# Layer norm's row scaling shared between the scalar and the vector engine, with new stage orders

### What does this kernel compute?

```python
x = _layernorm(x + _L0_gnn_ref(x, adj, q, k, v))     # tanh/exp attention masked by adj
x = _layernorm(x + _L1_gnn_ref(x, adj, Wi, ...))     # elu, sigmoid edges, aggregation
x = _layernorm(x + _L2_gnn_ref(x, adj, weight, bias))# Chebyshev convolution, K = 3
x = _layernorm(x + _L3_gnn_ref(x, adj, adj, ..., 5)) # gated recurrent unit, 5 steps

def _layernorm(x, axis=-1, eps=1e-5):
    m = jnp.mean(x, axis=axis, keepdims=True)
    v = jnp.var(x, axis=axis, keepdims=True)
    return (x - m) / jnp.sqrt(v + eps)
```

### What does the change do?

Stage `norm` on ACT scales tiles 0 and 1 only. A new stage `norm` in DVE's list scales tiles 2 and 3, as a `tensor_scalar` with multiply and add, and raises a semaphore of its own, `normed_late`. PE's transposes after a norm go through the new helper `turn_rows`, which waits for `normed` before tile 0 and for `normed_late` before tile 2. The store of the output and ACT's copy in `x3` wait for both. Two waits for `normed` go, in POOL's `x1` and DVE's `x3`. The lists of all four engines are new throughout, not only around the norms: PE takes `x1.3` later and `x2.0` ahead of `x2.1`, the steps of the recurrent layer come in another order between slots, and a round's list ends at `m3.0` where it ended at `r3.1`. The lists are shown in extracts.

```diff
@@ the orders, here the stretch of each engine around the first norms and x1 @@
 ORDER = {
     "tensor": """
...
-        rh4.3- query.1 scores01.0 t4.3- query.2 x0.3 scores01.1 scores23.0 scores23.1 query.3 scores01.2 mix.0 scores01.3
-        scores23.2 mix.1 scores23.3 mix.2 x1.0 mix.3 x1.1 xh.0 xh.1 gates.0 x1.2 edges.0 gates.1 xh.2 x1.3 edges.1 agg.0 xh.3
-        gates.2 sums1.0 edges.2 gates.3 self.0 agg.1 sums1.1 edges.3 out1.0 agg.2 self.1 sums1.2 agg.3 self.2 out1.1 sums1.3
-        self.3 out1.2 out1.3 x2.1 x2.0 cheb01.1 x2.2 cheb01.0 cheb01.2 x2.3 cheb23.1 cheb23.0 cheb01.3 cheb23.2 cheb23.3 lap1.1
...
+        x0.2 query.1 scores01.0 query.2 t4.3- scores01.1 scores23.0 x0.3 scores23.1 scores01.2 query.3 mix.0 scores01.3
+        scores23.2 mix.1 scores23.3 mix.2 x1.0 mix.3 x1.1 xh.0 xh.1 gates.0 x1.2 edges.0 gates.1 xh.2 edges.1 agg.0 gates.2 x1.3
+        sums1.0 xh.3 edges.2 self.0 agg.1 gates.3 edges.3 sums1.1 agg.2 self.1 out1.0 sums1.2 agg.3 self.2 out1.1 sums1.3 self.3
+        out1.2 x2.0 out1.3 x2.1 cheb01.0 cheb01.1 x2.2 cheb23.0 cheb23.1 x2.3 cheb01.2 cheb01.3 cheb23.2 cheb23.3 lap1.1 lap1.3
...
     """,
     "vector": """
...
-        scores23.0 scores01.1 query.3 scores23.1 sums0.0 scores01.2 scores23.2 spread0.0 sums0.1 scores01.3 spread0.1 scores23.3
-        sums0.2 spread0.2 x1.0 sums0.3 x1.1 xh.0 spread0.3 xh.1 x1.2 edges.0 xh.2 x1.3 edges.1 xh.3 sums1.0 edges.2 self.0
...
+        scores23.0 scores01.1 norm3.0- query.3 scores23.1 sums0.0 scores01.2 scores01.3 norm3.1- spread0.0 scores23.2 norm3.2-
+        sums0.1 norm0.0 spread0.1 scores23.3 sums0.2 norm3.3- spread0.2 norm0.1 x1.0 sums0.3 x1.1 xh.0 norm0.2 xh.1 spread0.3
...
     """,
@@ -269,7 +271,7 @@
         residual = sems("residual")
         var_ready = sems("var_ready")
         vector_done = sems("vector_done")
-        normed = sems("normed")
+        normed, normed_late = sems("normed"), sems("normed_late")
         stats_ready = sems("stats_ready")
         lap_sum = sems("lap_sum", PAIRS)
         cheb_out = sems("cheb_out", PAIRS)
@@ -320,6 +322,7 @@
                         sp.dma_start(xin[s][:, :, :], xg[(r + 1) * SLOTS + s]).then_inc(loaded[s], 16)
                 for s in range(SLOTS):
                     sp.wait_ge(normed[s], NORMS * (r + 1))
+                    sp.wait_ge(normed_late[s], NORMS * (r + 1))
                     sp.dma_start(og[r * SLOTS + s], X[s]).then_inc(stored[s], 16)
             for s in range(SLOTS):
                 sp.wait_ge(stored[s], 16 * (ROUNDS + 1))
@@ -366,7 +369,6 @@
 
             def stage_x1(s, r):
 
-                pool.wait_ge(normed[s], NORMS * r + 1)
                 pool.wait_ge(turned[s], TURNS * r + TURNED["x1"])
                 nc.gpsimd.tensor_tensor(X[s], X[s],
                                         bm_rows[:, :].unsqueeze(1).to_broadcast([P, TILES, D]), ALU.add).then_inc(pool_done[s], 1)
@@ -437,7 +439,7 @@
             def norm(s, r, layer):
 
                 act.wait_ge(pool_done[s], POOLS * r + POOL[f"shift{layer}"])
-                for t in range(TILES):
+                for t in range(TILES // 2):
                     last = nc.scalar.activation(X[s][:, t, :], X[s][:, t, :], ACT.Identity,
                                                 scale=rstd[s][:, t:t + 1], bias=shift[s][:, t:t + 1])
                 last.then_inc(normed[s], 1)
@@ -527,6 +529,7 @@
             def stage_x3(s, r):
                 i, o = s // 2, s % 2
                 act.wait_ge(normed[s], NORMS * r + 3)
+                act.wait_ge(normed_late[s], NORMS * r + 3)
                 nc.scalar.copy(nh_hi[i][:, :, o, :], X[s]).then_inc(nh_hi_ready[s], 1)
                 act.wait_ge(turned[s], TURNS * r + TURNED["x3"])
                 nc.scalar.copy(xT_hi[s][:, :], psB[s][:, :]).then_inc(xT_hi_ready[s], 1)
@@ -674,6 +677,14 @@
                     last = nc.vector.bn_aggr(out=mv[s][:, t, :], in_=stat[s][:, t, :])
                 last.then_inc(var_ready[s], 1)
 
+            def norm(s, r, layer):
+
+                dve.wait_ge(pool_done[s], POOLS * r + POOL[f"shift{layer}"])
+                for t in range(TILES // 2, TILES):
+                    last = nc.vector.tensor_scalar(X[s][:, t, :], X[s][:, t, :], rstd[s][:, t:t + 1], shift[s][:, t:t + 1],
+                                                   ALU.mult, ALU.add)
+                last.then_inc(normed_late[s], 1)
+
             def stage_x0(s, r):
                 dve.wait_ge(copied[s], COPIES * r + COPIED["x0"])
                 lo_part(xT_lo[s][:, :], psA[s][:, :], xT_hi[s][:, :]).then_inc(xT_lo_ready[s], 1)
@@ -795,7 +806,6 @@
 
             def stage_x3(s, r):
                 i, o = s // 2, s % 2
-                dve.wait_ge(normed[s], NORMS * r + 3)
                 dve.wait_ge(nh_hi_ready[s], NHS * r + NH["x3"])
                 lo_part(nh_lo[i][:, :, o, :], X[s], nh_hi[i][:, :, o, :]).then_inc(nh_lo_ready[s], 1)
 
@@ -836,6 +846,7 @@
                       "cheb23": stage_cheb23, "lap1": stage_lap1, "lap_lo": stage_lap_lo, "lap2": stage_lap2, "x3": stage_x3, "last": stage_last}
             for n in range(NORMS):
                 stages[f"spread{n}"] = lambda s, r, n=n: spread(s, r, n)
+                stages[f"norm{n}"] = lambda s, r, n=n: norm(s, r, n)
             stages["spread2"] = spread2
             for k in range(STEPS):
                 stages[f"m{k}"] = lambda s, r, k=k: stage_m(s, r, k)
@@ -932,9 +943,17 @@
                         last = nc.tensor.matmul(dst, E[s][:, t, n * P:(n + 1) * P], xv[s][:, t, :], start=(t == 0), stop=(t == TILES - 1))
                 last.then_inc(product[s], 1)
 
+            def turn_rows(s, r, count, dst):
+
+                pe.wait_ge(normed[s], NORMS * r + count)
+                for t in range(TILES):
+                    if t == TILES // 2:
+                        pe.wait_ge(normed_late[s], NORMS * r + count)
+                    last = nc.tensor.transpose(dst[:, t * P:(t + 1) * P], X[s][:, t, :], ident[:, :])
+                last.then_inc(turned[s], 1)
+
             def stage_x1(s, r):
-                pe.wait_ge(normed[s], NORMS * r + 1)
-                transpose_tiles(psA[s], lambda t: X[s][:, t, :]).then_inc(turned[s], 1)
+                turn_rows(s, r, 1, psA[s])
 
             def stage_xh(s, r):
                 pe.wait_ge(xT_lo_ready[s], XTS * r + XT["x1"])
@@ -976,8 +995,7 @@
                 last.then_inc(product[s], 1)
 
             def stage_x2(s, r):
-                pe.wait_ge(normed[s], NORMS * r + 2)
-                transpose_tiles(psA[s], lambda t: X[s][:, t, :]).then_inc(turned[s], 1)
+                turn_rows(s, r, 2, psA[s])
 
             def cheb(s, r, tiles):
                 for t in tiles:
@@ -1020,8 +1038,7 @@
 
             def stage_x3(s, r):
                 keep_warm("x3", s)
-                pe.wait_ge(normed[s], NORMS * r + 3)
-                transpose_tiles(psB[s], lambda t: X[s][:, t, :]).then_inc(turned[s], 1)
+                turn_rows(s, r, 3, psB[s])
 
             def stage_m(s, r, k, exact):
```

More of the change, by code:

```diff
@@ L38 @@
     "tensor": """
-        m3.3- t3.0- rh3.2- uh3.3- v3.1- rh3.1- r3.3- m4.0- uh4.0- v3.3- t3.1- t3.2- r4.0- rh3.3- m4.1- v4.0- uh4.1- r4.1- rh4.0-
-        m4.2- uh4.2- v4.1- t4.0- t3.3- r4.2- x0.0 rh4.1- v4.2- m4.3- rh4.2- t4.1- uh4.3- r4.3- x0.1 v4.3- t4.2- query.0 x0.2
-        rh4.3- query.1 scores01.0 t4.3- query.2 x0.3 scores01.1 scores23.0 scores23.1 query.3 scores01.2 mix.0 scores01.3
-        scores23.2 mix.1 scores23.3 mix.2 x1.0 mix.3 x1.1 xh.0 xh.1 gates.0 x1.2 edges.0 gates.1 xh.2 x1.3 edges.1 agg.0 xh.3
@@ L43 @@
-        gates.2 sums1.0 edges.2 gates.3 self.0 agg.1 sums1.1 edges.3 out1.0 agg.2 self.1 sums1.2 agg.3 self.2 out1.1 sums1.3
-        self.3 out1.2 out1.3 x2.1 x2.0 cheb01.1 x2.2 cheb01.0 cheb01.2 x2.3 cheb23.1 cheb23.0 cheb01.3 cheb23.2 cheb23.3 lap1.1
-        lap1.3 lap2.1 lap2.3 x3.0 m0.0 x3.1 uh0.0 m0.1 uh0.1 x3.2 r0.0 m0.2 r0.1 uh0.2 x3.3 v0.0 v0.1 r0.2 rh0.0 m0.3 rh0.1 v0.2
-        uh0.3 r0.3 t0.0 t0.1 rh0.2 v0.3 m1.0 m1.1 t0.2 rh0.3 uh1.1 r1.1 uh1.0 r1.0 v1.1 m1.2 t0.3 rh1.1 v1.0 rh1.0 uh1.2 r1.2
@@ L47 @@
-        t1.1 m1.3 t1.0 v1.2 uh1.3 r1.3 rh1.2 m2.1 v1.3 m2.0 rh1.3 t1.2 uh2.1 uh2.0 r2.0 m2.2 uh2.2 t1.3 r2.1 r2.2 v2.0 rh2.0
-        v2.1 m2.3 rh2.1 t2.0 v2.2 rh2.2 uh2.3 r2.3 m3.0 uh3.0 t2.2 v2.3 r3.0 t2.1 v3.0 rh2.3 m3.2 m3.1 uh3.2 t2.3 r3.2 uh3.1
-        rh3.0 v3.2 r3.1
+        uh2.3- r2.3- uh3.0- r3.0- rh2.1- v2.3- m3.2- t2.1- rh2.3- v3.0- m3.1- rh3.0- uh3.1- uh3.2- r3.1- r3.2- t2.3- v3.1- v3.2-
+        t3.0- rh3.1- m3.3- m4.0- rh3.2- uh4.0- t3.1- r4.0- uh3.3- r3.3- m4.1- v4.0- v3.3- t3.2- rh4.0- rh3.3- uh4.1- m4.2-
@@ new lines @@
+        uh4.2- r4.1- t4.0- t3.3- r4.2- v4.1- v4.2- rh4.1- m4.3- rh4.2- t4.1- uh4.3- r4.3- x0.0 v4.3- t4.2- x0.1 query.0 rh4.3-
+        x0.2 query.1 scores01.0 query.2 t4.3- scores01.1 scores23.0 x0.3 scores23.1 scores01.2 query.3 mix.0 scores01.3
```

(47 more changed lines are left out.)

### What does the profiler show before the change?

How to read it: one execution, slowest core, us unless ns; L and a number is a source line. 1 busy time by engine, 2 the same in 40 slices (tenths; PEclk the granted TensorE clock), 3 DMA queues, 4 the chain that set the end, 5 groups by cost and what they waited for, 6 DMA issues and landing times.

```text
span 1900.2 us, 26991 instructions
## 1 busy us (share of the span) xinstructions
PE 1785.6 (94%) x9515; PEld 1444.5 (76%) x9515; DVE 1334.3 (70%) x3022; ACT 1442.9 (76%) x2913; POOL 1104.3 (58%) x1169
## 2 busy tenths in 40 slices
PE   2999998999989999999998999989999999999997
PEld 2778887778867788678885888858887688877886
DVE  6776577765787657776578766877567766777656
ACT  1867788588875879668896788967879667896777
POOL 2355664466554664746647467465664556745666
PEclk6999999999999999999999999999999999999998
DMA  2000001000010000000000000100001000000000
GB/s 73 23 1 1 1 1 45 1 1 1 7 40 1 1 1 13 33 1 1 1 17 29 1 1 1 45 1 1 1 1 46 1 1 1 1 23 1 1 1 23
DMA packets 13481, 20.97 MB, mean 11 GB/s; under 512 B 2720, under 2 KB 5024, under 8 KB 13216
## 3 DMA queue, kind: packets, MB, share of 16 engines
q1 hardware_dynamic: 10768, 18.68, 2.9%
q10 hardware_dynamic: 2576, 0.53, 0.2%
HBM read 10.82 MB, written 8.39 MB: 10 GB/s over the span
## 4 chain that ended last, share of the span: by engine, by line
PE 77%; ACT 15%; DVE 6%; issue 1%; POOL 1%; DMA 0%; SPq 0%; ACTq 0%; DVEq 0%; POOLq 0%
PE psA L1032 8%; PE psA L1033 7%; PE psA L856 5%; PE psB L861 5%; PE psB L863 5%; PE psB L862 5%; PE psA L959 5%; ACT X L441 4%; PE psA L861 3%; PE psA L863 3%; PE psA L862 3%; ACT E L462 2%; ACT E L459 2%; ACT E L490 2%; PE psA L1067 2%; PE psB L1056 2%
## 5 line engine op out<-in xcount | busy, mean ns | idle before, releaser
L394 POOL TENSOR_TENSOR xT_lo<-E,xT_hi 128x512 fp32r<-128x512 f32 x160 | 206.7, 1292 | 189.1 <-ACT xT_hi L551 189.1
L1032 PE MATMUL psA<-adjT_hi,nh_hi 128*128 128x512 f32 x640 | 256.0, 400 | 7.0 <-DVE nh_lo L658 6.3
L441 ACT ACTIVATE X<-X,shift,rstd 128x128 f32<-128x128 f32 x512 | 212.4, 511 | 64.0 <-POOL shift L365 63.8
L1033 PE MATMUL psA<-adjT_hi,nh_lo 128*128 128x512 f32 x640 | 253.0, 395 | 0.0
L399 POOL TENSOR_TENSOR S<-S,H 128x512 f32<-128x512 f32 x160 | 211.7, 1325 | 65.8 <-ACT S L547 65.0
L389 POOL TENSOR_TENSOR xT_lo<-H,xT_hi 128x512 fp32r<-128x512 f32 x160 | 209.6, 1314 | 54.6 <-ACT xT_hi L559 32.2
L360 POOL TENSOR_TENSOR neg_mean<-zero_cols,mv 128x4 f32<-128x4 f32 x128 | 33.9, 265 | 294.5 <-DVE mv L674 293.6
L658 DVE TENSOR_TENSOR gT_lo<-psA,gT_hi 128x512 fp32r<-128x512 f32 x160 | 109.2, 687 | 111.0 <-ACT gT_hi L537 110.4
L810 DVE SCALAR_TENSOR_TENSOR E<-E,H 128x512 f32<-128x512 f32 x160 | 134.0, 846 | 74.0 <-ACT E L541 73.7
L1032 PEld LDWEIGHTS psA<-adjT_hi,nh_hi 128*128 128x128 f32 x640 | 120.1, 188 | 42.3 <-DVE nh_lo L658 14.1
L541 ACT ACTIVATE E<-psB,r_bias 128x512 f32<-128x512 f32 x160 | 109.2, 689 | 52.4 <-PE psB L863 52.1
(11 more groups left out here) (230 smaller groups left out, 5472.7 us busy)
## 6 DMA issues: line engine op xcount, KB each, us to landing
xin<-in_x SPq DMA_DIRECT2D x32, 256.0 KB, 3.0
out<-X SPq DMA_DIRECT2D x32, 256.0 KB, 2.0
E<-in_adj SPq DMA_DIRECT2D x1, 1024.0 KB, 6.1
E<-in_L_gnn_w_w SPq DMA_DIRECT2D x3, 128.0 KB, 6.7
E<-in_L_gnn_weight SPq DMA_DIRECT2D x1, 192.0 KB, 7.2
E<-in_L_gnn_u_w SPq DMA_DIRECT2D x2, 64.0 KB, 8.1
Wm_sb<-in_L_gnn_Wm ACTq DMA_DIRECT2D x1, 128.0 KB, 7.7
E<-in_L_gnn_q SPq DMA_DIRECT2D x1, 64.0 KB, 5.9
```

Of the source, the lines that this page charges most:

```text
L394: nc.gpsimd.tensor_tensor(xT_lo[s][:, :], rh[s], xT_hi[s][:, :].bitcast(F32), ALU.subtract).then_inc(pool_done[s], 1)
L441: last = nc.scalar.activation(X[s][:, t, :], X[s][:, t, :], ACT.Identity, scale=rstd[s][:, t:t + 1], bias=shift[s][:, t:t + 1])
L1032: nc.tensor.matmul(psA[s][:, :], hi, adjT_hi[:, m, :], start=(m == 0), stop=False)
L1033: last = nc.tensor.matmul(psA[s][:, :], lo, adjT_hi[:, m, :], start=False, stop=(exact and m == TILES - 1))
```

### How fast was the old version?

| | value |
|---|---|
| time, median of 3 (lowest to highest) | 1903.75 us (1902.79 to 1906.18) |
| the profiled execution: its own time / span | 1901.96 us / 1900.2 us |
| PE busy | 1785.6 us, 94% |
| ACT busy | 1442.9 us, 76% |
| DVE busy | 1334.3 us, 70% |
| POOL busy | 1104.3 us, 58% |
| mean granted TensorE clock, share of full speed | 0.986 |

### What happened to the run time?

The edit cost 0.56% of the run time.

The kernel after takes 1915.27 us (median, 1914.03 to 1916.78) beside 1904.94 us before (with a fourth execution of that kernel): 10.3 us more, ratio 1.0056 with a 95% interval of 1.0038 to 1.0073. The profiled execution of before is one of its fastest, 3.0 us under its median, so an account of the 13.7 us holds some microseconds that the medians do not.

A forecast was written before the change was run, and what follows sets the result against it. PE was taken to bound the kernel. About 10 us from scaled rows, 8 from low parts and 0.8 at the last norm, less about 2 for DVE, made net about 17 us: 1887 us, range 1870 to 1905.

The forecast's parts named there:

- PE bounds the kernel, and only its idle time can be won: Whole kernel: PE is busy 1785.6 of 1900.2 us, so only its 115 us of idle time can be won.
- 10 of the 20.9 us waited for scaled rows come back: PE's waits before its transposes: each about 1 us shorter where DVE is free, about 10 of 20.9 us back.
- 8 of the 21.7 us waited for low parts come back: PE's waits for the low part of transposed rows: 8 us back, behind a less crowded ACT and the new order.
- DVE rises to about 1420 us, the loads are only swapped, and 2 us stand against the gain: DVE from 1334 to about 1420 us, ACT from 1443 to about 1337; PE waits about 2 us for DVE.
- The last norm loses 0.8 us: End of the chain: the last norm, 0.49 + 0.38 + 0.77 us, gets about 0.8 us shorter.
- The way to the other side: DVE stands at norms, delaying other slots' low parts: 24 us cost, 1911 us; slower by over 0.2% given 0.18.

The follow-up runs named there:

- one pair of entries turned round: The kernel before with edges.0 put ahead of x1.2 on ACT and DVE, norms wholly on ACT: 1910.8 us, ratio 1.0035.
- the fastest run: The kernel after with x1.2 ahead of edges.0 on ACT and DVE, and DVE's scalings of norms 0 and 3 cut to one column: 1894.9 us.

### Why was the prediction wrong?

The prediction was 1887 us, 17 us faster, with a range of 1870 to 1905 us; 1915.3 us were measured.

**The main cause.** DVE's new scalings of norms 0 and 3 delay what TensorE waits for. Those norms fall in one place, around the first transposes of a round (`x1`), where DVE had little room: it was busy for 14.59 of 16 us before and for 15.64 of 16 us after, while ACT fell from 14.19 to 9.12 us. Cutting the DVE scalings of norms 0 and 3 to one column each, with every instruction and every order kept, gave back 7.8 of the 10.3 us. Dividing all norms in the old orders cost 34.5 us, and moving norms 0 and 3 alone back to ACT took 24.5 us of it away. With the short scalings and with the split of the third slot ahead of the edge gates again, the kernel took 1894.9 us, less than the one before. Those runs show the cause; the runs with short scalings leave part of the norm unscaled and are no faster kernel.

**What in these scalings costs.** A large part is likely their meeting with POOL. In seven of eight rounds one scaling takes 1.30 us instead of 0.34, beginning 0.11 us after an addition of POOL's and ending 0.08 us after it. The round without it is also the one with the short stretch (61.5 us at the full clock, the others 62.2 to 62.8). From the trace 0.96 us a round are an estimate of its price, 6.7 of the 9.7 us that the stretches lost at the full clock. With the division in the old orders a scaling of 2.36 us came on top, and TensorE waited 1.90 us in each round until it ended. DVE's share of busy time does not tell the runs apart: with the short scalings it was still busy for 15.38 of 16 us. But the short scalings took away the meeting and the length together, the first round lacks the other scalings of norm 3 as well, and no run moved POOL's addition alone. So how much is the meeting and how much the scalings' own length is not shown.

**PE bounds the kernel, and only its idle time can be won.** That held: 1790 of 1913.9 us are busy. But idle time is not all that can be lost. Busy time rose by 4.5 us, and the sum had no term for that: TensorE's busy time in a stretch is 55.4 us with a piece of low clock and 53.8 without, and four more stretches have one.

**10 of the 20.9 us waited for scaled rows come back.** More came back than that: the wait fell to 4.6 us, by 16.3. How much the division did and how much the later place of the fourth slot's transposes was not separated; in the old orders the division alone raised this wait to 32.2 us.

**8 of the 21.7 us waited for low parts come back, as ACT is less crowded.** This is the step that failed. The wait rose to 47.4 us, by 25.7. The low part is made by DVE after ACT's high part, and it was DVE that the scalings burdened. In one place of every round the new lists also put four tanh and four masked products ahead of the split, and TensorE stood 3.15 us. Yet putting the pair back alone changed 0.7 us. It made the stretch 1.2 us shorter in the first round, where no scaling of norm 3 comes ahead, and left it as it was in the seven others, where other waits for DVE, ACT and POOL took its place.

**DVE rises to about 1420 us, the loads are only swapped, and 2 us stand against the gain.** The price of most scalings was right (346 ns forecast, 340 ns the median, 82.3 us in all), but not of the seven that took 1.30 us. DVE rose to 1380.9 us, not 1420, since others of its instructions became shorter. The effect was judged by DVE's share of the whole span, 70% before, which says nothing of the stretch in which half of the scalings fall. Where 2 us were set against the gain, the stretches alone lost 9.7 us at the full clock. The Trainium skill says in "Perfetto Trace Analysis", section "Identifying the Most-Contended Engine", that for the vector and scalar engines the occupancy shows how contended one is, and to improve the highest first. Over the span that was ACT among the two here, 76% against 70%; in the window where the norms fall it was DVE, 91% against 89%. The work went to the engine that led in that window, and it cost time.

**The last norm loses 0.8 us.** The scalings did, from 1.65 to 0.88 us, and the end was still 0.3 us longer from the last `lap1` on.

**What was left out: the clock.** Before, it stood at 1.2 GHz for 3.4 us in four of eight x1 stretches, and such a stretch is 1.5 us longer (62.7 against 61.2). After, it did so in all eight, which is 6.0 us of the profiled difference of 13.7. Of the 10.3 us between the medians it is less. The kernel before took a span of 1899.4 us at a mean granted clock of 0.987 and of 1904.7 us at 0.983 in two of its executions, and the profiled one, 1900.2 us at 0.986, took 3.0 us less than the median. As an estimate from these, about 3 of the 10.3 us are the clock's. The pieces come where TensorE has just stood still. Before, they begin 0.5 to 1.3 us after the 2.62 us wait of the stretch ended. After, six of them begin within 0.5 us of the end of the 3.15 us wait, and two 0.5 us after a wait of 0.9 us ended. The Trainium skill, "TensorE: Matmul & The Clock Gate", Part 1, says that the clock follows how busy TensorE has been recently; the place of the pieces agrees. But four stretches of the kernel before have the same waits and no such piece, and extra matmuls that took 1.6 us of the longest wait removed only two of eight and no time (1915.7 us), so what exactly tips it was not settled.

**The way to the other side was named.** The prediction held 1911 us possible, with DVE standing in fixed order and delaying the low parts of other slots, and gave slower 0.18. The mechanism was near to what happened (not a norm whose shift was late, DVE stood only 2.8 us for those, but the scalings' own time, seven long ones among them); the chance was too small, because no window around the norms had been read.

### What carries over to other kernels?

Before work moves from one engine to another, read both engines' busy time in the windows where that work falls, not over the span: 70% on average was 91% at the place that mattered. Then read how long the moved instructions take there, the longest and not the mean: 364 ns on average hid seven of 1.30 us, each beside one of POOL's. In a kernel of fixed lists a placement of work and an order belong together, so a wait that one list entry seems to cause may be worth almost nothing until the work ahead of it is shorter (0.7 us against 12.6 us for the same swap). And where the waits fit the lengths badly, compare equal stages at an equal granted clock, round by round, first.

### What did the runs show of the hardware?

- A piece of low clock of 3.4 us costs this kernel 1.5 us, seen as two lengths of the same stretch in one execution (61.2 and 62.7 us) with nearly the same idle time of PE (7.4 and 7.3 us).
- Small shifts go with other numbers of such pieces, in one profiled execution each: 4 before, 7 with one pair of entries turned round, 12 with the division alone (one of them twice as long), 3 in the fastest run. The executions of one kernel differ too: two of the kernel before have spans of 1899.4 us at a mean granted clock of 0.987 and 1905.6 us at 0.983.
- Two scalings of 128x128 in a row take 0.60 us on DVE and 0.88 us on ACT, so halves of equal size do not end together.
- In the kernel after and with the division alone, every long scaling of 128x128 on DVE begins about 0.1 us after POOL has begun an elementwise operation of 128x512 or 128x1024, and ends 0.08 to 0.09 us after that operation: 1.30 us instead of 0.34 in seven rounds, and with the division alone 2.36 us in each round besides. The scaling just ahead of it, begun 0.15 us before POOL's operation, is not longer, and neither are scalings cut to one column, 0.27 us beside the same operations.
- DVE's busy time rose by 46.6 us although its new instructions are 82.3 us. Others became shorter, the product of the reset gate with the state from 846 to 786 ns each. Of its 160 instances 48 took over 0.85 us before and 32 after, and every one of these began while an operation of POOL's was running; the rest took about 0.69 us.
